# Edge-attribute loads of a GNN kernel moved from SyncE's queue to ScalarE's

**Profile.** One profiled execution on the slowest core, in us unless ns is written; L12 is line 12 of the kernel. 1 busy time (PEld: TensorE's weight loads), 2 busy tenths in 40 slices (PEclk: granted clock), 3 DMA queues, 4 the chain that ended last, 5 costly groups with the idle time before them and its releaser, 6 DMA issues.

```text
span 5265.4 us, 202038 instructions
## 1 busy us (share of the span) xinstructions
PE 4282.4 (81%) x71174; PEld 3542.6 (67%) x71174; DVE 3667.0 (70%) x6083; ACT 3328.4 (63%) x13887; POOL 3796.4 (72%) x3727
## 2 busy tenths in 40 slices
PE   1277777777777777777777749999999999999999
PEld 1266677777776776777777747777777777777775
DVE  8788888888888888888888754444444444444443
ACT  5399999999999989899999823333333333333332
POOL 4277777777777777777777647777777777777774
PEclk8699999999999989999999959999999999999999
DMA  1344444333444433323333334444444444444443
GB/s 66 131 117 115 117 116 116 117 112 114 116 117 118 116 83 83 86 81 85 86 81 84 97 84 111 112 111 111 111 111 111 111 111 111 111 111 111 111 111 78
DMA packets 530594, 550.73 MB, mean 105 GB/s; under 512 B 121200, under 2 KB 492048, under 8 KB 529527
## 3 DMA queue, kind: packets, MB, share of 16 engines
q1 hardware_dynamic: 413733, 455.52, 29.8%
q0 software_dynamic: 116800, 94.44, 9.1%
HBM read 457.36 MB, written 92.22 MB: 104 GB/s over the span
## 4 chain that ended last, share of the span: by engine, by line
PE 40%; POOL 23%; ACT 15%; issue 12%; DMA 5%; DVE 3%; SPq 1%; ACTq 0%; POOLq 0%; DVEq 0%
POOL slot_attributes L666 18%; PE ps L1606 9%; ACT xres L793 7%; PE ps L1617 7%; PE ps L1599 5%; PE ps L1603 4%; POOL g L629 4%; ACT ea L803 4%; DMA slot_attributes<-g,stage_slot 3%; PE ps L1490 3%; PE ps L1499 2%; PE ps L1585 2%; PE ps L1492 2%; ACT cells_more L793 2%; DVE ea L945 2%
## 5 line engine op out<-in xcount | busy, mean ns | idle before, releaser
L629 POOL DMA_INDIRECT g<-table,stage x2100 | 2114.1, 1007 | 779.2 <-issue 547.4
L666 POOL DMA_INDIRECT slot_attributes<-g,stage_slot x1550 | 1578.9, 1019 | 485.1 <-issue 457.4
L793 ACT ACTIVATE xres<-xres,quad 128x98 f32<-128x98 bf16 x4160 | 1180.4, 449 | 0.3 <-PE ps L1517 0.2
L1541 PE MATMUL ps<-rows 128*64 128x64 f32 x20384 | 842.5, 235 | 224.1 <-DVE rows L1199 224.0
L874 ACT ACTIVATE relw<-ps 128x448 f32<-128x448 f32 x434 | 237.1, 546 | 1221.3 <-PE ps L1606 1105.0
L803 ACT ACTIVATE ea<-ps,rows 128x64 f32<-128x64 f32 x4368 | 987.6, 370 | 28.4 <-PE ps L1541 25.5
L1541 PEld LDWEIGHTS ps<-rows 128*64 128x64 f32 x20384 | 752.5, 147 | 278.5 <-DVE rows L1199 263.9
L1552 PE MATMUL ps<-rel_b,ea 128*64 128x112 f32 x8736 | 669.0, 281 | 250.1 <-ACT ea L803 246.8
L1552 PEld LDWEIGHTS ps<-rel_b,ea 128*64 128x64 f32 x8736 | 534.4, 147 | 310.2 <-ACT ea L803 298.7
L912 DVE TENSOR_TENSOR rel_b<-ps,rows 128x784 f32<-128x784 f32 x728 | 701.0, 963 | 8.0 <-PE ps L1552 7.8
L1606 PEld LDWEIGHTS ps<-rows 128*64 128x64 f32 x12152 | 426.1, 137 | 243.1 <-issue 223.2
(11 more groups left out here) (196 smaller groups left out, 6447.9 us busy)
## 6 DMA issues: line engine op xcount, KB each, us to landing
rows<-cell_rows SPq DMA_DIRECT2D x1162, 224.0 KB
slot_attributes<-g SPq DMA_DIRECT2D x62, 784.0 KB
relw<-slot_attributes SPq DMA_DIRECT2D x434, 112.0 KB
g<-table,stage POOLq DMA_INDIRECT x2100
ea<-in_edge_attr_dram SPq DMA_DIRECT2D x315, 80.0 KB
g<-in_edge_attr_dram SPq DMA_DIRECT2D x310, 80.0 KB
slot_attributes<-g,stage_slot POOLq DMA_INDIRECT x1550
table<-rows SPq DMA_DIRECT2D x20, 312.5 KB
```

The source lines that it names most:

```text
L629: nc.gpsimd.indirect_dma_start(out=g[:, s, j, :], out_offset=None, in_=table_dram[L][:, :], in_offset=bass.IndirectOffsetOnAxis(ap=stage[: ...
L666: nc.gpsimd.indirect_dma_start(out=ea_dram[:, :], out_offset=bass.IndirectOffsetOnAxis(ap=stage_slot[:, c:c + 1], axis=0), in_=ea_out[:, u ...
L793: last = nc.scalar.mul(cells_kw[s % RING][:, j, v, :], cell_oh[:, k, :], kv_row[:, v, k:k + 1])
L1541: last = nc.tensor.matmul(found_p(g)[h * POS:(h + 1) * POS, n, :], lo_oh[:, HOT_AT[g], n, h, :], tab[:, h * HALF + g * GT + n, :], start=T ...
```

**Timings so far.**

- median of 3 runs: 5268.09 us (5267.68 to 5268.17)
- profiled execution: 5267.68 us
- its span: 5265.4 us
- TensorE (matmuls) busy: 4282.4 us, 81%
- VectorE busy: 3667.0 us, 70%
- ScalarE busy: 3328.4 us, 63%
- GpSimd busy: 3796.4 us, 72%
- GpSimd gathers, L629: 2100, mean 1007 ns
- GpSimd scatters, L666: 1550, mean 1019 ns

**Task.**

```python
edge_index = jnp.stack([src, dst])
h = jnp.maximum(_layernorm(x, axis=-1), 0.0)
x = x + _L0_gnn_ref(h, src, dst, edge_weight, L0_gnn_weight, L0_gnn_b)
h = jnp.maximum(_layernorm(x, axis=-1), 0.0)
x = x + _L1_gnn_ref(h, edge_index, edge_attr_32, L1_gnn_We, L1_gnn_be, L1_gnn_W1, L1_gnn_b1, L1_gnn_W2, L1_gnn_b2)
...
# _L0_gnn_ref
h = features * norm            # norm = rsqrt(in-degree)
msg = h[src] * edge_w[:, None]
agg = jax.ops.segment_sum(msg, dst, num_segments=N_NODES)
return (agg * norm) @ weight.T + b
...
# _L1_gnn_ref
msg = jax.nn.relu(x[src] + edge_attr @ We + be)
aggr = jax.ops.segment_sum(msg, dst, num_segments=x.shape[0])
h = (1.0 + EPS) * x + aggr
return jax.nn.relu(h @ W1 + b1) @ W2 + b2
```

**Modification.** The three loads into `ea_out` are no longer issued by SyncE, between the fifth and the sixth spread of a round and behind a wait for the scatters, but by ScalarE, right behind its copy into `stage_slot`, which waits for the same scatters. The last batch, before staged after the last round on ScalarE, is now staged in beat 6 of round 104, before round 105.

```diff
@@ -490,13 +490,6 @@
-            def load_scatter(b):
-                count = min(SPI, SSEC - SPI * b) if isinstance(b, int) else SPI
-                wait(sp, scattered, 16 * TILES * SPI * b)
-                sp.sem_inc(turn, 1)
-                for u in range(count):
-                    sp.dma_start(ea_out[:, u, :], ea_flat[SPI * b + u]).then_inc(ea_out_loaded, 16)
-
             def first_layer(i, late=False):
@@ -513,8 +506,6 @@
                     sp.wait_ge(b_lo_stored, 16 * i)
                     for g in range(NGRP):
                         spread_rows(i - 1, g)
-                        if g == SLOTS:
-                            load_scatter(i - 1)
             sp.wait_ge(zeros_ready, 1)
             first_rounds_in_parts(sp, first_layer)
 
@@ -758,6 +749,8 @@
                 wait(act, scattered, 16 * TILES * n)
                 act.sem_inc(turn, 1)
                 nc.scalar.copy(stage_slot[:, 0:count * TILES], rel_f[:, bass.ds(n * TILES, count * TILES)]).then_inc(slot_staged, 1)
+                for u in range(count):
+                    act.dma_start(ea_out[:, u, :], ea_flat[n + u]).then_inc(ea_out_loaded, 16)
@@ -830,11 +823,10 @@
                         scale_cells(i, beat - 1)
                     if beat == 5 and within(i, 0, GSEC - 2):
                         stage_next(i)
-                    if beat == 6 and within(i, 1, NB - 1):
+                    if beat == 6 and within(i, 1, NB):
                         stage_scatter(i + 1, late)
 
             first_rounds_in_parts(act, first_layer)
-            stage_scatter(NB + 1, True)
             deviations(1)
```

**Predicted.** The prediction took GpSimd to bound layer 1's sorting rounds. It summed 5268 + 2 + 3 = 5273 us, expecting 0 to 10 us leaked in the rounds and likelier 3 us lost at the layer's end; range 5258 to 5306.

**After the run.** Slower: a run takes 0.75% more time than it did.

The changed kernel took 5310.27 us in the median of 4 runs (5305.5 to 5313.8), the kernel before, run beside it, 5268.13 us (4 runs, 5267.68 to 5278.6). The ratio is 1.0075, with a 95% interval of 1.0057 to 1.0092: slower by 0.75%. The profiled execution took 5302.82 us, with a span of 5300.5 us against 5265.4 us before.

A forecast was written before the change was run, and what follows sets the result against it.

The forecast's parts named there:

- What bounds the rounds: Layer 1's sorting rounds: GpSimd fills 398.7 of 400 us, about 27 us a round, and the change shortens none.
- What three issues cost ScalarE: Sorting rounds: issuing the three loads takes 1.4 to 1.6 us a round on ScalarE, against 1.39 us on SyncE.
- ScalarE's wait of 1.71 us: Sorting rounds: the issues fit into ScalarE's wait for scatters, about 0.1 to 0.3 us left; 0 to 0.1 us a round leaks.
- the lead of the next gather's index: Sorting rounds, first reserve for a late round: the index is staged 2.8 us before the gather uses it.
- second reserve: Sorting rounds: the loads are first used 6.3 us after the first issue, which catches a late round.
- The end of the layer: End of layer 1: earlier row spreads against ScalarE's earlier scatter wait, a few us either way, 3 us of loss likelier.
- idle 4.17 us: End of layer 1: ScalarE's idle time from the last two row spreads, which SyncE would no longer hold back.
- earlier wait for the scatters: End of layer 1: ScalarE waits for scatters one round sooner, before its last seven groups; no separate size given.
- The larger risk: Sorting rounds: at 0.8 us an issue on ScalarE, a round grows by at most 0.7 us, 70 us in all; half gives 5305 us.

**Why the prediction was wrong.**

**What bounds the rounds: right for the kernel before.** The prediction said that the rounds (the passes of the sorting loop, with fifteen scatters and five gathers of GpSimd in each) are bound by GpSimd, and read its instructions and their 0.30 us of issue as 398.7 of 400 us. The runs agree: with the loads on ScalarE in one issue the kernel took 1.0002 times as long as the kernel before, and with 0.11 and 0.59 us a round of idle copies on ScalarE 1.0016 and 1.0012 times. It also said that nothing in the change makes the rounds shorter, and nothing did.

**What three issues cost ScalarE: right.** The forecast was 1.4 to 1.6 us a round. The idle time before the copy that ScalarE makes next grew from 28.3 us in 97 rounds to 175.8 us in 103, from 0.29 to 1.71 us each. From the start of the copy into `stage_slot` to the start of that next copy it is 1.96 us where it was 0.49, so 1.47 us more. The Trainium skill (DMA: Bandwidth & Descriptors, "Issuing engines are not separate DMA queues") says that DMAs started by different engines interleave on the same 16 DMA engines, and that another issuing engine only saves the sequencer's time to start them, which it calls usually small beside the DMA itself. The trace agrees with the first part as far as it shows it: 25.42 MB went over to ScalarE's queue, the total stayed 550.73 MB, and no time was gained. The engine that took the issues over paid for them, here 1.47 us a round.

**That ScalarE's wait of 1.71 us would absorb them: the step that failed.** In each round ScalarE waited on average 1.71 us for GpSimd's scatters to land, and the prediction set the 1.4 to 1.6 us against that. It counted the lead of the next gather's index, 2.8 us between ScalarE's staging of it and GpSimd's use, as a reserve that would catch the late rounds, and expected 0 to 0.1 us of loss a round. The loss was 27.35 - 26.96 = 0.39 us. (Its second reserve, the 6.3 us between the loads and their first use, held: the scatters waited for the loads once, behind the last round of the loop.) Two readings were wrong:

- ScalarE's wait and the lead of the index are not two reserves. ScalarE starts its part of a round when the scatters have landed and stages the index near the end of it, so whatever is put behind that start moves the index too. From the copy into `stage_slot` to the index it took 23.48 us before and 25.09 us in the changed kernel (99 rounds), and the lead fell from 2.43 to 1.45 us (90 rounds).
- The 2.8 us was one round out of an alternating series (1.9, 2.8, 1.9, 2.8 and so on, never under 1.67), and not all of it could be spent: in the kernels before and after, with one issue, and with 0.11 and 0.59 us of idle copies, no gather in those 90 rounds started less than 1.08 us behind the staging. The usable part was about 1.3 us on average and 0.6 us in the tightest rounds. Against that, 0.6 us of extra ScalarE time cost nearly nothing (0.02% and 0.12% in two kernels) and 1.5 us did not fit.

**The main cause, shown.** It is ScalarE's time in the round: the three issues take 1.47 us of it, and with that the index of the next gather comes too late for GpSimd. With the loads left on SyncE and 1.56 us of idle copies on ScalarE instead, the kernel was 0.83% slower (interval 0.66 to 1.00), as the changed one with 0.75% (0.57 to 0.92). With the loads on ScalarE in a single issue, which adds 0.55 us, it was 0.02% slower (-0.08 to 0.12). The time is lost where GpSimd waits for the index. This is the sum for the changed kernel: its gathers waited 37.0 us in 33 rounds for the index; less the usual 0.30 us each that is 27.1 us. The other idle time of its gathers beyond 0.30 us each grew from 1.9 to 5.8 us. Its instructions took 7.0 us more over the whole kernel (scatters 1578.9 to 1620.0 us, gathers 2114.1 to 2080.0 us), and 6.9 us more in the 100 rounds alone. Together that is 38.0 of the 38.7 us by which the rounds grew.

**Why 1.5 us costs 0.4 us a round although the averages fit.** ScalarE's own time, 26.96 - 1.71 + 1.47 = 26.72 us, is under GpSimd's 26.96 us, yet a round takes 27.35 us. The traces show a closed path through both engines that spans two rounds: from ScalarE's copy into `stage_slot` to the index that it stages behind it, from there to the gather that uses it, and from that gather over the next fifteen scatters and their landing to the copy into `stage_slot` that waits for them. Averages over 99 rounds, in us:

| | copy to index | index to gather | gather to copy | half of the sum |
|---|---|---|---|---|
| kernel before | 23.48 | 2.42 | 28.01 | 26.96 |
| changed kernel | 25.09 | 1.44 | 28.15 | 27.34 |
| twelve idle copies (1.56 us) | 25.18 | 1.36 | 28.07 | 27.30 |
| eighteen idle copies (2.11 us) | 25.52 | 1.14 | 28.13 | 27.40 |

The rounds measured 26.96, 27.35, 27.31 and 27.41 us. So ScalarE's extra time costs a round half of what the lead doesn't give up. In the changed kernel the first part grew by 1.61 us (1.47 us of issues and about 0.1 us more of waits for TensorE), the lead gave 0.98 us, the third part grew by 0.14 us: half of 0.77 us is the loss of 0.39. With 2.11 us of idle copies the lead gave up 1.28 us, down to 1.14, and that is why the further delay cost so little. What is not shown is why the lead stays at 1.44 us on average when 1.08 us was possible. In 33 rounds GpSimd waited for ScalarE's index and in 56 ScalarE for GpSimd's scatters; that the alternation of such rounds keeps the lead from being used up is argued from this, and no run changed it alone.

**TensorE's clock is not needed for the loss.** In the changed kernel the granted clock read 0.88 between 1000 and 1400 us, where it had read 0.92. But between 2200 and 2600 us it read 0.91 in both, and GpSimd still did 291 instructions instead of 295; and with 2.11 us of idle copies it read 0.93 in the first stretch, with the same 293 instructions there as in the changed kernel.

**The end of the layer: the path was wrong, and the sign.** The prediction weighed ScalarE's idle 4.17 us there against its earlier wait for the scatters, and took 3 us of loss as likelier. From the last copy into `stage_slot` in the loop to the first squaring of the second normalisation it took 3085.60 - 3027.41 = 58.2 us, and 3050.99 - 2989.65 = 61.3 us before: about 3 us of gain. Neither of the two terms set it. The 4.17 us did shrink to 0.32 and ScalarE's last group of rows did start later, 44.7 us behind that copy instead of 35.2, but in both kernels VectorE then still waited for the reload of the node features, 21.05 us before and 8.38 us now. SyncE issued this reload 27.6 us behind the copy before and 23.9 us behind it now. In the two kernels with the loads on ScalarE it came 23.4 and 23.9 us behind; in the kernel before and those with idle copies, which leave the loads on SyncE, 27.4 to 31.6 us. So the change gave a few us back at the end because SyncE, free of the loads, issued this reload sooner, a DMA that the prediction did not have in its sum.

**The larger risk it named pointed the right way with the wrong condition.** It put 5305 us to an issue cost of 0.8 us each (5268 and half of its 70 us are 5303). The cost was as forecast, about 0.5 us each, and the time was 5310 us.

**What to carry to other kernels.**

An engine's average wait is not a budget for new work when another engine waits for what it makes later in the same round. Look for the product with the smallest lead over its user, take the lead over many rounds and not from one, and subtract the handover that is never used up (1.08 us here). Where the two engines wait for each other, add up the closed path and divide by the rounds that it spans: here each us of new work that the lead did not give up cost half a us a round. Where a DMA has to be issued from a busy engine, join its parts into one issue: here that turned a loss of 0.75% into none.

**What the runs showed of the hardware.**

An issue of a plain DMA held ScalarE longer than its own record says. The records have a median of 340 ns, in the loop with two register operations of 46 and 29 ns to each, and three issues span 1.35 us; ScalarE's next copy started 2.01 us after the copy ahead of them. A single issue with one more dimension took 362 to 444 ns in its record and left 0.84 us of idle time. Short copies on ScalarE overlap far more than their durations say: twelve of 83 columns had a mean of 312 ns each, but took only 2.03 us in all, since they started 0.16 us apart, and six of them added 0.59 us.
